# Blanking every place of the sorted buffer during attention, in place of one tile behind each expert's last token

## The chip, the cores and the metric

The program runs on one core of one Trainium2 chip. The metric is the time of one execution on the device, in microseconds (us). Engines are named as in the profile: PE is TensorE (PEld its weight loads), DVE is VectorE, ACT is ScalarE, POOL is GpSimd, SP is SyncE. SPq is SP's queue of DMA issues; every transfer of this text that concerns the change is issued there.

## What is computed

One block of a transformer over x of shape (4, 1024, 128), in float32, with a modulation computed from a small input c:

```
h = layernorm(x) * (1 + ca) + sa
x = x + ga * attention(h)          # 16 heads of 8; heads 0-7 causal, heads 8-15 causal within 32 keys
h = layernorm(x) * (1 + cb) + sb
x = x + gb * ffn(h)

ffn(h): logits = h @ w_router.T; each token goes to the one expert of 16 with the largest logit
        masked = sigmoid(logit) * h for that expert
        expert = (up * silu(gate)) @ down[e],  gate, up = split(masked @ gate_up[e])
        result = expert + (silu(h @ w_gate.T) * (h @ w_up.T)) @ w_down.T
```

There are 4,096 tokens. How many go to one expert is known only at run time.

## The kernel before, in words

There are four stages. **Setup** (to about 80 us) computes the modulation, the norm and the projections, and stores q and k as three bfloat16 parts each, and v, to DRAM. **Attention** (to 378 us) works through 8 units: unit s is batch s // 2 and half of the heads, 4 global ones (G) and 4 local ones (L). Two buffers take units in turn (`NU = 2`). **Dense** (to about 476 us) is the output projection, the second norm, the router, the shared expert, and the sorting of the tokens: each token's scaled row of 129 words (128 values and its own number; 516 bytes) is written to its place in `sorted_d` by POOL's indirect DMAs (line 1329). **Experts** (to 560 us) loads 48 tiles of 128 sorted rows, multiplies, and sends each row back to its token's place in `expert_d`; a last stage adds and stores.

`sorted_d` has one region of 4,096 + 128 places for each expert (`REGION`, 33 tiles of 128 places) and 16 tiles more at its end. An expert's last tile of tokens is rarely full, and the places behind the last token must hold blank rows: zeros, and a row number that lies beyond the tokens. The 16 tiles at the end are blanked by one DMA at line 796, in attention. The places behind each expert's last token are blanked in the dense stage: once the counts are known (`s_freed`, line 1501), SP for 11 experts and ACT for 5 read the first free place from a tile and issue one DMA of 128 rows there (`blank_tails`, lines 1276 to 1282; ACT's are issued ahead of its last two silus, line 1377). SP then waits for these 16 transfers (line 1725) before it loads the expert stage's tiles (line 1731).

**Order in attention.** `plan()` computes one list of steps at build time, and each engine walks this list in order. PE is in-order: for each unit it makes scores twice. The first pass (line 1111 for G, line 1140 for L) feeds only the row maxima, which DVE reduces (lines 944, 956). POOL splits the maxima into three bfloat16 parts (line 830), PE turns them (line 1101), DVE copies them to `m_rows` (line 966), and SP moves them by two small DMAs of 12 KB into three rows of `q_rep`, where the second pass takes them up as part of its contraction (`rows`, line 780). The second pass is `score_g` (line 1023) and `score_l` (line 1054), then ACT's exp (line 910), then the product with the values (lines 1069, 1083). The first `score_g` of a unit waits for that unit's rows: `pe.wait_ge(s_m[G], (s + 1) * ROWS_IN)`.

SP walks the same list. At a unit's last global product (`weigh_g`, the 12th chunk) it issues `load(s + 2, G)`: 15 DMAs for q, k and v of the unit that takes this buffer next (lines 151, 156). At the last local product (`weigh_l`) it issues `load(s + 2, L)`, 15 more. Right behind `load(s + 2, G)` stand, in list order, `rows(s + 1, G)` and `rows(s + 1, L)`, and then `load(s + 2, L)`. Loads are there for units 2 to 7, so for s from 0 to 5.

Of the kernel before, what the change touches and what calls it, by code (L numbers as in the profile page):

```python
# [7 lines left out]
I32 = mybir.dt.int32  # L8
# [4 lines left out]
P = 128  # L13
B, S, E = 4, 1024, 128
TPB = S // P
NT = B * TPB
# [4 lines left out]
NE, F = 16, 256  # L21
# [18 lines left out]
REGION = B * S + P  # L40
RW = E + 1
# [97 lines left out]
def load_unit(sp, work, q_parts_d, k_parts_d, v_d, s_load, s, quad):  # L139

    b, u = s // NU, s % NU
    cols = slice(b * S, (b + 1) * S)
    pairs = slice(2 * quad, 2 * quad + 2)
    for tile, parts_d, runs in ((q_of(work, u), q_parts_d, Q_RUNS), (k_of(work, u), k_parts_d, K_RUNS)):
        tile = tile.rearrange("p (h s) -> p h s", h=UH // 2)
        heads = parts_d.rearrange("(g p f) i d s -> g f p i d s", p=2, f=2)[u + NU * quad]
        for f in range(2):
            row = f * ROWS
            for i0, i1 in runs:
                end = row + (i1 - i0) * D  # L150
                sp.dma_start(tile[row:end, pairs, :],
                             heads[f, :, i0:i1, :, cols].rearrange("p i d s -> (i d) p s")).then_inc(s_load[u][quad], 16)
                row = end
    vals = v_d[b].rearrange("p (t h w) -> p t h w", t=TPB, h=H)
    h0 = 4 * (u + NU * quad)
    sp.dma_start(values_of(work, u)[:, :, 4 * quad:4 * quad + 4, :], vals[:, :, h0:h0 + 4, :])\
        .then_inc(s_load[u][quad], 16)
# [549 lines left out]
def attention(nc, sem, psum, work, attn_sb, ident, identb, masks, q_parts_d,  # L707
# [42 lines left out]
    s_dense_w, s_dense_steps, s_blank = sem("dense_weights_in"), sem("dense_weights_gated"), sem("blank_rows_out")  # L750
# [23 lines left out]
    def on_sync(sp):  # L774
        def rows(s, quad):
            u = s % NU
            sp.wait_ge(s_mrows[quad], s + 1)
            for f in range(2):
                row = f * ROWS + KS
                sp.dma_start(q_rep[u][row:row + NPART, 2 * quad:2 * quad + 2, :],  # L780
                             m_rows[quad][f * NPART * 2 * TPB:(f + 1) * NPART * 2 * TPB, :]).then_inc(s_m[quad], 16)

        def load(s, quad):
            load_unit(sp, work, q_parts_d, k_parts_d, v_d, s_load, s, quad)

        load(0, L)
        sp.wait_ge(*ready["ones"])
        load(1, G)
        rows(0, G)
        load(1, L)  # L790
        for name, w in (("wo", woT), ("wr", wrT), ("wg", wgT), ("wu", wuT)):
            sp.dma_start(dense_w[name][:, :], w).then_inc(s_dense_w, 16)
        sp.dma_start(dense_w["wd"][:, :, :], wdT.rearrange("(c p) e -> p c e", p=P)).then_inc(s_dense_w, 16)

        sp.wait_ge(s_zero, 3)
        sp.dma_start(sorted_d[NE * REGION:, :].rearrange("(r p) e -> p r e", p=P),
                     dense_w["blank"][:, NE:2 * NE, :]).then_inc(s_blank, 16)

        for kind, s, *which in order[FIRST:]:
            if kind == "turn_m":  # L800
                rows(s, which[0])
            elif kind == "weigh_g" and which[0] == len(CHUNKS) - 1 and s + NU < UNITS:
                if s == 0:
                    for stored in ready["stored"]:
                        sp.wait_ge(*stored)
                sp.wait_ge(s_weigh, weighed(s, which[0]))
                load(s + NU, G)
            elif kind == "weigh_l" and which[0] == TPB - 1 and s + NU < UNITS:
                sp.wait_ge(s_weigh, weighed(s, len(CHUNKS) + which[0]))
                load(s + NU, L)  # L810
        sp.wait_ge(s_blank, 16)
        for quad in (G, L):
            sp.wait_ge(s_m[quad], UNITS * ROWS_IN)

# [382 lines left out]
LATER = 2  # L1197


def dense(nc, sem, psum, x_sb, attn_sb, ident, mod_cols, mod_rows, dense_w, gate_up, down, sorted_d, w_all,  # L1200
# [20 lines left out]
    placed = part(4 * NE).rearrange("p (t e) -> p t e", t=4)  # L1221
    pick_b = part(4 * NE // 2).bitcast(BF16).rearrange("p (t e) -> p t e", t=4)
    lower, added = part(NE), part(NE)
    before, ones = part(P // 2).bitcast(BF16), part(P // 2).bitcast(BF16)
    token = part(NT)
    rows = [part(4 * RW).rearrange("p (t e) -> p t e", t=4) for _ in range(2)]


    free_row, free_i, first_row, steps_of = part(NE), part(NE).bitcast(I32), part(NE), part(NT)
    tri16 = part(NE * NE).rearrange("p (e f) -> p e f", e=NE)  # L1230
    count, tiles, ends = part(NE), part(NE), part(NE)
    cmp = part(NE * NT)
# [1 line left out]
    expert_f, start_f, row_f = part(1), part(1), part(1)  # L1234

    s_ew = sem("expert_weights_in")
    s_tc, s_t, s_freed, s_tail = sem("table_constants"), sem("table_steps"), sem("free_rows_ready"), sem("tails_blank")
    s_columns, s_turned = sem("table_columns_ready"), sem("table_columns_turned")
    s_c = sem("dense_constants_made")
    s_table = sem("table_rows_ready")  # L1240
    s_aT, s_attnT, s_y = sem("attn_turned"), sem("attnT_ready"), sem("attn_projected")
    s_x2 = sem("x2_ready")
# [9 lines left out]
    s_rows, s_pos = sem("rows_scaled"), sem("places_ready")  # L1252
    s_scat = [sem("even_rows_sorted"), sem("odd_rows_sorted")]
    HALVES = 2 * B

    ON_SP = 11
    tile = [slice(t * P, (t + 1) * P) for t in range(4)]
    shape = [P, 4, NE]

# [14 lines left out]
            for c in range(2):  # L1274
                step(b, c)

    def blank_tails(eng, of):

        eng.wait_ge(s_freed, 1)
        for e in of:  # L1280
            row = eng.value_load(free_i[0:1, e:e + 1], min_val=0, max_val=NE * REGION - P)
            eng.dma_start(sorted_d[bass.ds(row, P), :], dense_w["blank"][:, e, :]).then_inc(s_tail, 16)

    def on_sync(sp):
        w_e = w_all.rearrange("p (e w) -> p e w", e=NE)
        sp.dma_start(w_e[:, :, 0:2 * F], gate_up.rearrange("e h f -> h e f")).then_inc(s_ew, 16)
        for f in range(2):
            sp.dma_start(w_e[:, :, 2 * F + f * E:2 * F + (f + 1) * E],
                         down[:, f * P:(f + 1) * P, :].rearrange("e p h -> p e h")).then_inc(s_ew, 16)
        blank_tails(sp, range(0, ON_SP))  # L1290

    def on_gpsimd(pool):
        small = dict(allow_small_or_imprecise_dtypes=True)
# [40 lines left out]
    def on_scalar(act):  # L1334
# [64 lines left out]

        over_halves(act, step)  # L1400
        for m in range(HALVES - LATER, HALVES):
            first = ON_SP + 3 * (m - HALVES + LATER)
            blank_tails(act, range(first, min(first + 3, NE)))
            silu_of(m)

    def on_vector(dve):
# [53 lines left out]
        def step(b, c):  # L1460
# [37 lines left out]
            if not exists(b, c, 1):  # L1498

                place_rows(b, c)  # L1500
                dve.tensor_copy(free_i, free_row).then_inc(s_freed, 1)

            if n >= LATER:
                multiply(n - LATER)
# [51 lines left out]
    def on_tensor(pe):  # L1556
# [117 lines left out]
        for m in range(HALVES - LATER, HALVES):  # L1674
# [7 lines left out]
                mm.then_inc(s_turned, 1)  # L1682
            down_of_shared(m)

    return on_sync, on_gpsimd, on_scalar, on_vector, on_tensor, dict(rows=s_scat, tails=s_tail, table=s_table, weights=s_ew, placed=s_freed, added=s_x2)


def experts(nc, sem, psum, ident, sorted_d, expert_d, w_all, expert, tile_row, part, ready):
# [33 lines left out]
    def on_sync(sp):  # L1722
        for s in ready["rows"]:
            sp.wait_ge(s, 64 * B)
        sp.wait_ge(ready["tails"], 16 * NE)
        sp.wait_ge(ready["table"], 1)
        for c in range(ET):
            if c >= TILES_IN:
                sp.wait_ge(s_back[c % 4], 16 * ((c - TILES_IN) // 4 + 1))
            row = sp.value_load(tile_row[0:1, c:c + 1], min_val=0, max_val=NE * REGION + NE * P - P)  # L1730
            sp.dma_start(h_in[c % TILES_IN], sorted_d[bass.ds(row, P), :]).then_inc(s_in[c % TILES_IN], 16)
# [188 lines left out]
```

## Time and profile before

| | |
|---|---|
| time, median of 3 runs | 581.82 us (578.89 to 585.79) |
| the profiled execution, its own time | 581.35 us |
| its span in the trace | 579.6 us |
| mean granted clock of TensorE | 0.922 |
| PE busy | 494.8 us (85% of the span) |
| DVE, ACT, POOL busy | 388.9, 317.2, 182.8 us |
| DMA | 51.37 MB in 63,531 packets, mean 89 GB/s |
| of it SP's queue (q1) | 57,600 packets, 43.45 MB, 28.5% of 16 engines' span |

"Busy" is the time in which an engine has an instruction in work. The share of DMA is over 16 DMA engines, each of which takes packets one after the other. Times in rows are counted from the start of the span.

### The profile page before, as it was taken

How to read it: one execution, taken by the hardware profiler on the slowest of the kernel's cores; microseconds unless marked ns; L12 is line 12 of the kernel's file. 1: busy time of each engine (PE TensorE's matmuls, PEld its weight loads, DVE VectorE, ACT ScalarE, POOL GpSimd, SP SyncE). 2: the span in 40 equal slices, each digit the busy share in tenths (PEclk: the TensorE clock that was granted, in tenths of full speed). 3: DMA queues.
4: the chain of work that ended last, by engine and by line, in shares of the span. 5: the costliest groups of instructions: out<-in, count | busy, mean ns of one | idle time of the engine just before them, and what ended most of it. 6: DMA issues, size and time to landing. Idle time of an engine off the chain costs nothing. (4 is left out here: it accounts for less than half of the span.)

```text
span 579.6 us, 15879 instructions
## 1 busy us (share of the span) xinstructions
PE 494.8 (85%) x6108; PEld 300.6 (52%) x6108; DVE 388.9 (67%) x943; ACT 317.2 (55%) x530; POOL 182.8 (32%) x270
## 2 busy tenths in 40 slices
PE   2787949999999999999999998867998779999900
PEld 1454423553544535446455452455676549999800
DVE  6797956958778596795886940057687446666507
ACT  1666006758587585775757759624666214555500
POOL 7444950010000101001000055025454504777704
PEclk9989557999999999999999999977999898999965
DMA  7069737043330423303324000085100223333127
GB/s 190 10 205 311 236 89 156 7 91 60 78 78 11 91 54 78 78 3 81 74 63 92 1 8 1 1 307 151 33 25 32 81 63 85 96 94 85 45 79 221
DMA packets 63531, 51.37 MB, mean 89 GB/s; under 512 B 24657, under 2 KB 48209, under 8 KB 63457
## 3 DMA queue, kind: packets, MB, share of 16 engines
q1 hardware_dynamic: 57600, 43.45, 28.5%
q0 software_dynamic: 2592, 5.33, 3.0%
q10 hardware_dynamic: 3264, 1.58, 1.0%
q8 instruction: 49, 0.80, 0.6%
q14 instruction: 26, 0.20, 0.1%
HBM read 31.82 MB, written 18.12 MB: 86 GB/s over the span
## 5 line engine op out<-in xcount | busy, mean ns | idle before, releaser
L910 ACT ACTIVATE work<-psum 128x1024 f32<-128x1024 f32 (+2 forms) x224 | 187.3, 872 | 117.3 <-PE psum L1033 55.7
L944 DVE TENSOR_REDUCE work<-psum 128x1 f32<-128x512 f32 (+3 forms) x320 | 179.8, 629 | 20.7 <-PE psum L1119 19.5
L1111 PE MATMUL psum<-work 56*128 56x512 bf16 (+3 forms) x384 | 101.0, 348 | 2.4 <-DVE psum L929 2.0
L1069 PE MATMUL psum<-work 128*9 128x512 f32 (+3 forms) x768 | 80.6, 493 | 0.3 <-ACT work L924 0.3
L830 POOL TENSOR_TENSOR work<-work 128x32 bf16<-128x32 f32 x16 | 4.0, 251 | 237.9 <-DVE work L950 198.0
L1023 PE MATMUL psum<-work 59*128 59x512 bf16 (+3 forms) x384 | 70.2, 331 | 2.6 <-ACT work L910 2.2
L1111 PEld LDWEIGHTS psum<-work 56*128 56x128 bf16 x384 | 29.8, 95 | 74.6 <-DVE work L944 65.1
L1738 POOL DMA_INDIRECT expert_d<-work x48 | 49.9, 1039 | 42.9 <-ACT work L1765 24.6
L1818 PE MATMUL psum<-work 128*128 128x128 f32 x384 | 51.9, 279 | 1.3 <-DVE work L1783 1.3
L981 DVE RECIPROCAL work<-psum 128x16 f32<-128x16 f32 x32 | 8.1, 254 | 61.8 <-PE psum L1094 61.8
L1818 PEld LDWEIGHTS psum<-work 128*128 128x128 f32 x384 | 47.8, 196 | 1.5 <-ACT work L1752 1.5
L1116 PE MATMUL psum<-mask_qk,halves 64*128 64x128 bf16 x256 | 43.3, 228 | 0.0
L1119 PE MATMUL psum<-mask_qk,halves 64*128 64x64 bf16 x256 | 38.8, 195 | 0.0
L1783 DVE COPY work<-work 128x768 f32 x48 | 26.9, 561 | 15.9 <-issue 15.6
L1329 POOL DMA_INDIRECT sorted_d<-work x32 | 31.3, 978 | 14.3 <-issue 10.9
L1759 ACT ACTIVATE work<-psum 128x256 f32<-128x256 f32 x48 | 18.5, 386 | 29.4 <-PE psum L1818 29.4
L1023 PEld LDWEIGHTS psum<-work 59*128 59x128 bf16 x384 | 24.6, 94 | 16.3 <-ACT work L910 10.7
L1033 PE MATMUL psum<-mask_kq,halves 64*128 64x128 bf16 x256 | 33.0, 216 | 0.0
L1048 PE MATMUL psum<-mask_lk,halves 64*128 64x320 bf16 x256 | 31.5, 300 | 0.2 <-ACT work L910 0.2
L1083 PE MATMUL psum<-work 128*9 128x160 f32 (+2 forms) x576 | 29.7, 283 | 2.2 <-ACT work L924 1.3
L1029 PE MATMUL psum<-mask_kq,halves 64*128 64x64 bf16 x256 | 30.6, 192 | 0.0
L1827 PE MATMUL psum<-work 128*128 128x128 f32 x192 | 29.8, 278 | 0.5 <-DVE work L1790 0.5
(193 smaller groups left out, 892.2 us busy)
## 6 DMA issues: line engine op xcount, KB each, us to landing
work<-q_parts_d SPq DMA_DIRECT2D x64, 64.0 KB
work<-gate_up_dram SPq DMA_DIRECT2D x1, 4096.0 KB, 14.6
work<-sorted_d SPq DMA_DIRECT2D x48, 64.5 KB, 1.9
q_parts_d<-work SPq DMA_DIRECT2D x12, 256.0 KB, 3.8
k_parts_d<-work SPq DMA_DIRECT2D x12, 256.0 KB, 3.9
work<-q_parts_d SPq DMA_DIRECT2D x32, 96.0 KB
work<-k_parts_d SPq DMA_DIRECT2D x32, 96.0 KB
v_d<-work SPq DMA_DIRECT2D x4, 576.0 KB, 5.3
```

Source lines behind the costliest of these rows:

```text
L910: act.activation(dst, src, ACT.Exp).then_inc(s_exp, 1)
L944: dve.tensor_reduce(maxes[G][:, SIDE[h], first:first + by * (count - 1) + 1:by], bank[:, 0:count * cols].rearrange("p (c k) -> p c k", c=c ...
L1023: mm = pe.matmul(bank, k_rep[u][products(f, KM), p, kb * P:(kb + 1) * P], q_rep[u][products(f, KM), p, q0:q0 + w], start=j == 0, stop=not ...
L1033: mm = pe.matmul(bank[:, 0:P], masks["halves"][side(f), 1, :], masks["kq"][side(f)].rearrange("p a c -> p (a c)"), start=False, stop=True, ...
L1048: pe.matmul(psum[:, 2 * (n % 2) + f, 0:2 * BAND].rearrange("p (c q) -> p c q", c=2), masks["halves"][side(f), a, :], masks["lk"][side(f), ...
L1069: mm = pe.matmul(psum[32 * h:32 * h + VW, OUT, q0 - half * HALF:HALF], v_u[u][:, kb, h, :], probs[(s * STEPS + c) % NPROBS][:, SIDE[h], 0: ...
L1111: mm = pe.matmul(bank[:, to:to + cols], q_rep[u][products(f), p, qt * P:(qt + 1) * P], k_rep[u][products(f), p, k0:k0 + cols], start=to == ...
L1116: pe.matmul(diagonal, masks["halves"][side(f), 0, :], masks["qk"][side(f)].rearrange("p a c -> p (a c)"), start=False, stop=False, skip_gr ...
L1119: mm = pe.matmul(diagonal[:, ROWS:P], masks["halves"][side(f), 1, :], masks["qk"][side(f), 0, :], start=False, stop=True, skip_group_check ...
L1329: pool.indirect_dma_start(sorted_d[:, :], bass.IndirectOffsetOnAxis(ap=pos[c][:, t:t + 1], axis=0), rows[c][:, t, :], None).then_inc(s_sca ...
L1738: pool.indirect_dma_start(expert_d[:, :], bass.IndirectOffsetOnAxis(ap=h_in[c % TILES_IN][:, E:E + 1].bitcast(I32), axis=0), y_out[c % 4], ...
L1818: mm = pe.matmul(psum[:, 3 + c % 2, f * P:(f + 1) * P], w_tile[c % 4][:, f * P:(f + 1) * P], h_inT[c % 4], start=True, stop=True)
```

## The change

All 16 regions of `sorted_d` are blanked whole in attention. `blank(2)` issues two DMAs on SP, one for each of two experts; each writes 33 tiles x 128 rows = 4,224 rows of 516 bytes (2.18 MB) from one column of the tile `blank`, which is read 33 times over. `blank(2)` stands behind each `load`, until all 16 experts are done: behind `load(s + 2, G)` and `load(s + 2, L)` for s = 0 to 3, eight calls. In all 67,584 rows, 34.9 MB. The transfers for the places behind the last tokens (`blank_tails`), their semaphore, the copy that turned the free places into integers and SP's wait for them go.

```diff
@@ attention, on_sync @@
+        blanked = [0]
+
+        def blank(experts):
+
+            for e in range(blanked[0], min(blanked[0] + experts, NE)):
+                sp.dma_start(sorted_d[e * REGION:(e + 1) * REGION, :].rearrange("(r p) w -> p r w", p=P),
+                             dense_w["blank"][:, e:e + 1, :].broadcast_to([P, REGION // P, RW])).then_inc(s_blank, 16)
+            blanked[0] = min(blanked[0] + experts, NE)
+
         for kind, s, *which in order[FIRST:]:
             if kind == "turn_m":
                 rows(s, which[0])
...
                 sp.wait_ge(s_weigh, weighed(s, which[0]))
                 load(s + NU, G)
+                blank(2)
             elif kind == "weigh_l" and which[0] == TPB - 1 and s + NU < UNITS:
                 sp.wait_ge(s_weigh, weighed(s, len(CHUNKS) + which[0]))
                 load(s + NU, L)
-        sp.wait_ge(s_blank, 16)
+                blank(2)
+        assert blanked[0] == NE
+        sp.wait_ge(s_blank, 16 * (NE + 1))
@@ dense @@
-    def blank_tails(eng, of):
-
-        eng.wait_ge(s_freed, 1)
-        for e in of:
-            row = eng.value_load(free_i[0:1, e:e + 1], min_val=0, max_val=NE * REGION - P)
-            eng.dma_start(sorted_d[bass.ds(row, P), :], dense_w["blank"][:, e, :]).then_inc(s_tail, 16)
...
-        blank_tails(sp, range(0, ON_SP))
...
-            first = ON_SP + 3 * (m - HALVES + LATER)
-            blank_tails(act, range(first, min(first + 3, NE)))
             silu_of(m)
...
-                dve.tensor_copy(free_i, free_row).then_inc(s_freed, 1)
+                dve.sem_inc(s_freed, 1)
@@ experts, on_sync @@
-        sp.wait_ge(ready["tails"], 16 * NE)
         sp.wait_ge(ready["table"], 1)
```

## Rows read from the trace of the kernel before

**Rows 1.** The page: busy time, share of the span, instructions.
```profile
PE 494.8 (85%) x6108; PEld 300.6 (52%) x6108; DVE 388.9 (67%) x943; ACT 317.2 (55%) x530; POOL 182.8 (32%) x270
```

**Rows 2.** Stretches of attention: length, busy (count) by engine, PEclk, DMA share, GB/s.
```profile
104.00:140.00 36.00, 35.84 (x616) 17.87 (x611) 27.65 (x55) 24.16 (x32) 2.49 (x10) 1.00 0.32 63
...
212.00:248.00 36.00, 35.22 (x597) 17.59 (x594) 27.19 (x55) 24.55 (x32) 2.48 (x10) 1.00 0.27 63
```

**Rows 3.** Waits of PE's weight loads, 104 to 378 us: total, times, longest.
```profile
PEld psum L1111 <- DVE work L944: 53.0, 91, 0.9
...
PEld psum L1023 <- DMA work<-work: 0.5, 2, 0.3
```

**Rows 4.** Timeline of SP's queue: start, length, line, transfer, count (merged).
```profile
92.49 0.47 SPq L796 DMA_DIRECT2D sorted_d<-blank  x1
93.00 3.55 SPq L780 DMA_DIRECT2D work<-work  x2
114.44 2.88 SPq L151 DMA_DIRECT2D work<-q_parts_d  x6
...
120.80 7.17 SPq L780 DMA_DIRECT2D work<-work  x4
128.00 2.54 SPq L151 DMA_DIRECT2D work<-q_parts_d  x6
...
150.51 2.42 SPq L151 DMA_DIRECT2D work<-q_parts_d  x6
...
222.63 2.42 SPq L151 DMA_DIRECT2D work<-q_parts_d  x6
...
260.65 2.42 SPq L151 DMA_DIRECT2D work<-q_parts_d  x6
```

**Rows 5.** Timeline of DVE and PEld around the start of unit 1's second pass.
```profile
120.06 0.21 DVE L966 COPY work<-psum 96x128 bf16<-96x128 bf16 x1
...
124.57 0.10 PEld L1023 LDWEIGHTS psum<-work 59*128 59x128 bf16 x2 [0.27 <-DMA work<-work]
```

**Rows 6.** Line 796's transfer: issue to landing (KB, us); stretches as in Rows 2.
```profile
sorted_d<-blank SPq DMA_DIRECT2D x1, 1032.0 KB, 8.8
...
93.60:95.60 2.00, 2.00 (x44) 1.11 (x39) 1.84 (x4) 1.51 (x2) 0.00 (x0) 1.00 1.11 300
95.60:98.60 3.00, 2.85 (x32) 0.84 (x27) 2.93 (x5) 2.46 (x4) 0.00 (x0) 1.00 1.22 168
...
93.60:101.20 7.60, 7.45 (x93) 2.57 (x91) 7.37 (x14) 6.23 (x8) 0.00 (x0) 1.00 0.83 153
```

**Rows 7.** Line 780, 85 to 130 us: min/median/max ns; packets, 92.9 to 96.6, 97.6 to 100.
```profile
L780 SPq DMA_DIRECT2D work<-work x6: 697/714/2284, 93.0 to 127.3; - x6
...
DMA packets 1746, 0.95 MB, mean 257 GB/s; under 512 B 32, under 2 KB 1745, under 8 KB 1745
...
DMA packets 433, 0.19 MB, mean 78 GB/s; under 512 B 117, under 2 KB 433, under 8 KB 433
```

**Rows 8.** DMA busy tenths, 128 to 140 us, in 40 slices of 0.3 us.
```profile
DMA  0014747677795987787657769999860000000000
```

**Rows 9.** After PE's wait at 73 to 81 us: stretch as in Rows 2; mean ns.
```profile
82.00:93.00 11.00, 10.13 (x191) 4.99 (x191) 3.74 (x7) 3.45 (x4) 1.24 (x5) 0.50 0.48 124
...
L1023 PE MATMUL psum<-work 59*128 59x512 bf16 (+1 forms) x8 | 2.2, 558 | 0.9 <-ACT work L910 0.9
...
L1023 PE MATMUL psum<-work 59*128 59x512 bf16 x15 | 3.8, 380 | 0.0
```

**Rows 10.** Timelines and waits around the removed transfers of the dense stage.
```profile
454.26 1.28 ACT L1377 ACT_TABLE_LOAD   x1
...
455.66 11.76 SPq L1282 DMA_DIRECT2D sorted_d<-blank  x11
...
SPq L1725 <- DMA sorted_d<-blank: 1.8, 1, 1.8
...
470.03 0.37 SPq L1731 DMA_DIRECT2D work<-sorted_d  x1
...
475.70 0.38 PE L1809 MATMUL psum<-ident,work 128*128 128x128 f32 x2
```

More of the change, by code:

```diff
@@ L1226, in dense @@
     rows = [part(4 * RW).rearrange("p (t e) -> p t e", t=4) for _ in range(2)]
-    free_row, free_i, first_row, steps_of = part(NE), part(NE).bitcast(I32), part(NE), part(NT)
+    free_row, first_row, steps_of = part(NE), part(NE), part(NT)
     tri16 = part(NE * NE).rearrange("p (e f) -> p e f", e=NE)
@@ L1236, in dense @@
     s_ew = sem("expert_weights_in")
-    s_tc, s_t, s_freed, s_tail = sem("table_constants"), sem("table_steps"), sem("free_rows_ready"), sem("tails_blank")
+    s_tc, s_t, s_freed = sem("table_constants"), sem("table_steps"), sem("free_rows_ready")
     s_columns, s_turned = sem("table_columns_ready"), sem("table_columns_turned")
@@ L1254, in dense @@
     HALVES = 2 * B
-    ON_SP = 11
     tile = [slice(t * P, (t + 1) * P) for t in range(4)]
@@ L1683, in on_tensor @@
             down_of_shared(m)
-    return on_sync, on_gpsimd, on_scalar, on_vector, on_tensor, dict(rows=s_scat, tails=s_tail, table=s_table, weights=s_ew, placed=s_freed, added=s_x2)
+    return on_sync, on_gpsimd, on_scalar, on_vector, on_tensor, dict(rows=s_scat, table=s_table, weights=s_ew, placed=s_freed, added=s_x2)
 def experts(nc, sem, psum, ident, sorted_d, expert_d, w_all, expert, tile_row, part, ready):
```

## The prediction

> **What bounds the kernel now.** I read the busy times of the page first: PE works 85% of the span [rows 1]. Stretches of attention, the stage that the change touches, show more: in 36 us PE is busy 35.8 and 35.2 us at a granted clock of 1.00, and the 16 DMA engines are busy only 27 to 32% of the time [rows 2]. So PE sets the pace there, and whatever makes PE wait lengthens the kernel. The waits of its weight loads say what PE waits for now: DVE's maxima, 53 us in 91 short pieces, and for the small DMA of row maxima 0.5 us in all, twice [rows 3]. That last row looks like nothing, and is the one that matters. The timeline shows why it is small: unit 1's maxima are copied by DVE at 120.06, SP issues their DMA at 120.80, and PE begins the second pass at 124.57, having waited 0.27 us for it [rows 4, 5]. The DMA arrives just in time; there is no slack. SP issues it late because it stands behind load(2, G), whose 15 DMAs take SP from 114.44 to 120.80 [rows 4].
>
> **What the change adds on that path.** Between load(s + 2, G) and rows(s + 1, G) now stand two transfers of 4,224 rows each, 8,448 packets of 516 bytes or 4.36 MB, on the same queue. SP's time for issuing them is nothing (0.47 us for line 796's [rows 4]). What counts is whether the 12 KB DMA behind them has to wait until they are through, and how long they take.
>
> Does it wait? The trace has one case of just this form, line 796's transfer: 2,048 packets of 516 bytes, the same direction, the same order of rows, issued at 92.49, with line 780's DMAs right behind at 93.00. The first of these held SP's queue 2,284 ns where 698 to 714 is usual, and its 96 packets of 256 bytes (12 KB twice, in rows of 256) are not among the few packets under 512 bytes up to 96.6 (32, about as many as DMAs end with), but are among the 117 from 97.6 to 100, when line 796's traffic ends [rows 7]. So the queue is first in, first out for each DMA engine, and I take it that rows wait for all that was issued before them.
>
> How long does it take? Line 796's transfer starts at 300 GB/s, falls to 168 within 2 us and stays there; its whole stretch with the thin tail is 153, and 1,032 KB take 8.8 us from issue to landing [rows 6]. A transfer four times as long runs mostly at the settled rate, so I take 168 GB/s: 4.36 MB / 168 GB/s = 25.9 us for one blank(2), called B below. Bounds: at 300 GB/s B is 14.5 us; at 8.8 us for each 2,048 rows it is 36.3 us. Below 14.5 nothing in the rows goes.
>
> The Trainium skill speaks against so long a transfer: "DMA: Bandwidth & Descriptors", section "Specifications", puts the least size for line rate at 512 B, which 516 passes, and the share of HBM of one core at 358 GB/s, by which B would be an estimated 12.2 us and the whole change some 34 us. The rows settled at 168 GB/s under this very shape disagree with it, so it stands only beside the sum.
>
> **The sum, unit by unit.** Let R be the time at which a unit's second pass can start.
> First unit touched: load(2, G) is issued at 114.44. A load's traffic lasts 9.3 us from its issue (128.0 to 137.3, slices 2 to 30 of 0.3 us [rows 8]), so it is through at 123.7; then B, then 0.8 us for the rows themselves: R1 = 150.4, where it was 124.57. **+25.8 us.** PE has nothing to do meanwhile: the list is in order, and the product that releases load(2, L), weigh_l, stands behind this score.
> Then the cycle repeats. From R to the issue of the next load(L) 3.4 us (124.57 to 128.00 [rows 4, 5]); its traffic 9.3; blank(2) behind it, B; by then, 38.6 us after R, PE has long passed the point of load(s + 3, G), which it reaches 26 us after R (124.57 to 150.51 [rows 4, 5]), so this load is drained or issued at once when the queue gets free: its issue time, 6.4 us (114.44 to 120.80 [rows 4]), stands for it; B again; 0.8 for the rows. Together 19.9 + 2B = 71.7 us, where the load(G) issues of before are 36.06 us apart (114.44, 150.51, ..., 222.63, three cycles [rows 4]). So in these units DMA, not PE, is the bound: **+35.6 us each, three times (units 2, 3, 4), 107 us.**
> Then load(5, L) with the last blank(2), and load(6, G) without one: R5 = R4 + 3.4 + 9.3 + B + 6.4 + 3.7 (the rows' own time as before, 120.80 to 124.5) = R4 + 48.7, against 38.0 us (222.63 to 260.65 [rows 4]): **+10.7 us.** After that nothing is left to blank.
> This is 25.8 + 107 + 10.7 = 143.5 us, and 8 us more or less for each us of B.
>
> **TensorE's clock.** PE stands still five times, for 11 to 36 us. After its wait at 73 to 81 us it ran at 0.50, which is the level of 1.2 GHz, from 82 to 93 us, and score matmuls took 558 ns in place of 380 [rows 9]. In the four units whose wait for DMA comes next, only the 3.4 us up to the issue of load(L) count, since later PE work hides under the blanks; 47% of 3.4 us is 1.6 us, 6.4 in all. After R5 PE is the bound again: up to 11 us at the lower level cost up to 5 us, I take 4. **+10 us.** Bounds: 3 and 15.
>
> **What the change takes away.** SP's 11 transfers of 455.66 to 467.4, ACT's 5, and SP's wait of 1.8 us for them [rows 10]. Without them SP could load expert tiles some 2 us before 470.03. But PE takes up the first tile only at 475.70, when its shared-expert work is done, and loads need about 2 us; that work is the cover, and SP stays ahead through the stage at 1.1 us a tile. On ACT the silu behind the blanks waits for its table load (454.26 to 455.54 [rows 10]) anyway. I cost all this at 0; bounds: a gain of 2 us, a loss of 0. The wait for the blanks at attention's end costs nothing: the last is through at R4 + 38.6, which is 150.4 + 3 x 71.7 + 38.6 = 404 us, some 125 us ahead of the new end of attention. If that cover were gone, it would be at most one B.
>
> **Sum:** 581.35 (this execution's own time, 0.5 below the median of 581.82, which I let go) + 143.5 + 10 = **735 us.**
>
> **The rivals.**
> *The settled rate is better.* If a long transfer returns to the fresh rate of 300 GB/s, B = 14.5: +14.4, a cycle of 48.9 (+12.8 three times), nothing for R5 (queue free before PE comes), +5 for the clock: 58 us, 639 us. For it: the first 2 us. Against: 3 us at 168 that show no recovery [rows 6]. With B between 14.5 and 19.6 the time lies between 639 and 680. Chance 0.09.
> *The rate falls further.* With 33 tiles for one partition in place of 16 and no end in sight, B = 36.3: 143.5 + 8 x 10.4 + 15 = 242, 823 us. For it: the rate went down, not up, with length; DMAs split unevenly over 16 engines, and the slowest decides. Above 790: chance 0.08.
> *Rows are not held, and the kernel is not slower.* If the DMA engines took line 780's packets beside the blanks (each engine in turn from both), R would stay at 124.57; the 67,584 packets would fill the 68 to 73% of DMA time that is idle [rows 2], and only the tail's saving would be left: 579.5 to 581 us, not slower. It decides at one place, the landing of rows behind a blank: within 3.8 us of the issue it holds, at some 8 us for 1 MB ahead it doesn't. For it: much idle DMA time. Against: rows 7, and the blanks alone would need 208 us of DMA at 168 GB/s between 121 and 244 us, so that later loads would come late even then. Chance 0.03.
> *The change doesn't blank 33 tiles*, because a source read 33 times over is moved in a cheaper way: also near 581. The packets would be missing from SP's queue. I see no reason for it: 0.01, within the case above.
>
> **How the numbers follow.** Forecast 0.80, better rate 0.09, worse rate 0.08, not held 0.03. The range takes B from 19.6 us (+19.5, +23 three times, +4.4, +6: 680 us) to 33 us (143.5 + 8 x 7.1 + 10: 792, so 790): 680 to 790. Against a bound of 1%, about what a measurement can tell from no change: faster 0.01, within 1% 0.02, slower 0.97.
>
> **What would show each step.** SP's queue: 67,584 packets more, 125,000 in all, some 35 MB more written. PE: waits of L1023 (or its weight load) for the DMA of `work`, one of some 25 us and three of some 30 to 35, then one of 10, and no more after. Load(G) issues near 114, 176 to 184 and then 72 us apart. DMA busy near full from 120 to 400 us, at about 168 GB/s while blanks run. Attention ending near 530 in place of 378; stages behind it as long as before, SP's first expert load about 2 us earlier relative to them. The prediction would be wrong at its root if rows landed 4 us after their issue with a blank ahead, and wrong in size if blanks ran above 220 or below 130 GB/s.

## The result, and the profile after

The changed kernel takes **715.24 us** (4 runs, 710.81 to 716.98) where the kernel before takes 581.72 us: a ratio of 1.228, 95% interval 1.218 to 1.237. It is slower by some 133 us. The profiled execution took 713.62 us, with a span of 711.8 us and a mean granted clock of 0.826 (0.922 before). Forecast were 735 us and a range of 680 to 790, so the measured time is 20 us below the forecast and inside the range.

The page of the changed kernel, its busy times, slices and packets:

```profile
PE 523.8 (74%) x6108; PEld 314.9 (44%) x6108; DVE 390.2 (55%) x942; ACT 318.6 (45%) x530; POOL 182.5 (26%) x270
...
PE   4888599159706950795099999998789987899930
...
DMA  6379352969995999499949613100370001233207
...
DMA packets 129066, 85.18 MB, mean 120 GB/s; under 512 B 24656, under 2 KB 113744, under 8 KB 128992
```

PE has four holes between slice 6 and slice 20, and DMA is full around each. Where blanks run, the share of DMA in the stretches below is above 1 (1.24): the packets that the profile records for one DMA engine overlap there, so "one after the other" in the section on the time before is not exact. The packets are 129,066 in place of 63,531: the 67,584 of the regions more, the 2,048 of the tails less. DVE, ACT and POOL did the work that they did before [rows 1]; PE is busy 29 us longer with the same 6,108 matmuls, at a mean granted clock of 0.826 in place of 0.922.

What PE's weight loads waited for from 104 to 510 us (line, what ended the wait, total us, times, longest), the changed kernel:

```profile
PEld psum L1035 <- DMA work<-work: 97.1, 5, 25.6
PEld psum L1123 <- DVE work L956: 53.4, 92, 0.9
PEld psum L1152 <- issue: 17.0, 32, 4.0
```

Line 1035 is line 1023 of before, the first score of the second pass; line 1123 is 1111, line 1152 is 1140. The wait for the small DMA of row maxima has gone from 0.5 us to 97.1 [rows 3]; the wait for DVE's maxima is the same 53. The five waits, from the timeline of PE's weight loads, are:

```profile
151.10 0.11 PEld L1035 LDWEIGHTS psum<-work 59*128 59x128 bf16 x2 [24.57 <-DMA work<-work]
...
219.46 0.10 PEld L1035 LDWEIGHTS psum<-work 59*128 59x128 bf16 x2 [24.24 <-DMA work<-work]
...
288.65 0.10 PEld L1035 LDWEIGHTS psum<-work 59*128 59x128 bf16 x2 [25.55 <-DMA work<-work]
...
356.42 0.11 PEld L1035 LDWEIGHTS psum<-work 59*128 59x128 bf16 x2 [22.36 <-DMA work<-work]
...
401.85 0.10 PEld L1035 LDWEIGHTS psum<-work 59*128 59x128 bf16 x2 [0.34 <-DMA work<-work]
```

Four real ones and one that is nothing. These are the times R1 to R5 of the prediction. The queue of SP between the first two shows where they come from:

```profile
123.72 8.88 SPq L804 DMA_DIRECT2D sorted_d<-blank  x2
132.64 22.98 SPq L780 DMA_DIRECT2D work<-work  x4
155.66 2.55 SPq L151 DMA_DIRECT2D work<-q_parts_d  x6
...
161.68 8.53 SPq L804 DMA_DIRECT2D sorted_d<-blank  x2
179.55 6.25 SPq L151 DMA_DIRECT2D work<-q_parts_d  x6
...
189.88 12.76 SPq L804 DMA_DIRECT2D sorted_d<-blank  x2
202.69 21.29 SPq L780 DMA_DIRECT2D work<-work  x4
```

The rows' DMAs are issued by 132.64 and PE gets them at 151.10. To account for the 132 us by stage, both traces are divided at the issues of load(L) (line 151) and at the first load of expert weights. Columns are as in rows 2: length, busy by engine, PEclk, DMA share, GB/s. The changed kernel:

```profile
155.66:224.02 68.36, 40.64 (x612) 19.65 (x610) 27.52 (x53) 25.47 (x33) 2.49 (x10) 0.72 1.04 161
...
361.59:404.90 43.31, 42.02 (x616) 20.47 (x615) 28.22 (x58) 25.24 (x32) 2.49 (x10) 0.87 0.95 153
404.90:508.32 103.42, 98.29 (x1554) 46.12 (x1553) 57.79 (x119) 73.89 (x95) 18.69 (x33) 1.00 0.14 34
508.32:711.80 203.48, 156.01 (x1084) 133.24 (x1084) 123.62 (x357) 84.83 (x220) 97.43 (x104) 0.85 0.31 94
```

The same stretches of the kernel before:

```profile
128.00:163.85 35.85, 35.70 (x609) 17.71 (x607) 27.31 (x54) 25.15 (x33) 2.49 (x10) 1.00 0.31 63
...
237.10:274.15 37.05, 37.01 (x616) 18.47 (x615) 28.38 (x59) 25.24 (x32) 2.49 (x10) 1.00 0.26 61
274.15:377.58 103.43, 98.31 (x1554) 46.17 (x1552) 57.82 (x119) 73.86 (x95) 18.68 (x33) 1.00 0.14 34
377.58:579.60 202.02, 152.59 (x1084) 129.87 (x1084) 123.74 (x358) 84.80 (x220) 97.77 (x104) 0.88 0.34 100
```

From the start to the first of these load(L) issues the changed kernel is 27.7 us longer (155.66 against 128.00), of which 2.5 were there before the first blank (load(2, G) at 116.94 against 114.44 [rows 4]), so the first wait costs 25.2. The three cycles that follow take 68.4, 69.2 and 68.4 us against 35.9, 36.1 and 37.1: 96.8 together. The fifth unit costs 6.3 (43.3 against 37.05), the rest of attention nothing (103.42 against 103.43), the stages behind it 1.5, at a clock of 0.85 against 0.88. Sum: 2.5 + 25.2 + 96.8 + 6.3 + 0 + 1.5 = 132.3 us, the difference of the spans.

### The profile page after: what moved, and what is told of

Same layout as the page of the kernel before. It is cut to its first block and busy times, and to the rows that moved or that the text cites. A ratio compares the mean times of both kernels' runs of the same rounds, so it can differ in the third digit from the quotient of the medians.

```text
span 711.8 us, 15794 instructions
## 1 busy us (share of the span) xinstructions
PE 523.8 (74%) x6108; PEld 314.9 (44%) x6108; DVE 390.2 (55%) x942; ACT 318.6 (45%) x530; POOL 182.5 (26%) x270
## 2 busy tenths in 40 slices
DMA packets 129066, 85.18 MB, mean 120 GB/s; under 512 B 24656, under 2 KB 113744, under 8 KB 128992
## 5 line engine op out<-in xcount | busy, mean ns | idle before, releaser
L1035 PE MATMUL psum<-work 59*128 59x512 bf16 (+3 forms) x384 | 73.8, 346 | 97.3 <-DMA work<-work 94.7
L1123 PE MATMUL psum<-work 56*128 56x512 bf16 (+3 forms) x384 | 104.3, 357 | 2.1 <-DVE psum L941 1.6
L1035 PEld LDWEIGHTS psum<-work 59*128 59x128 bf16 x384 | 25.0, 95 | 113.1 <-DMA work<-work 97.1
L1737 POOL DMA_INDIRECT expert_d<-work x48 | 49.7, 1035 | 43.3 <-ACT work L1764 24.3
L1817 PE MATMUL psum<-work 128*128 128x128 f32 x384 | 52.0, 280 | 1.3 <-DVE work L1782 1.3
L1128 PE MATMUL psum<-mask_qk,halves 64*128 64x128 bf16 x256 | 46.0, 239 | 0.0
L1131 PE MATMUL psum<-mask_qk,halves 64*128 64x64 bf16 x256 | 41.0, 204 | 0.0
L1095 PE MATMUL psum<-work 128*9 128x160 f32 (+2 forms) x576 | 33.5, 318 | 5.3 <-issue 3.9
L1060 PE MATMUL psum<-mask_lk,halves 64*128 64x320 bf16 x256 | 33.7, 320 | 0.2 <-ACT work L922 0.2
L968 DVE TENSOR_REDUCE work<-psum 128x8 f32<-128x512 f32 x32 | 21.9, 691 | 18.3 <-PE psum L1152 18.1
L1758 ACT ACTIVATE work<-psum 128x256 f32<-128x256 f32 x48 | 18.6, 387 | 29.4 <-PE psum L1817 29.4
```

Source lines behind the costliest of these rows:

```text
L1035: mm = pe.matmul(bank, k_rep[u][products(f, KM), p, kb * P:(kb + 1) * P], q_rep[u][products(f, KM), p, q0:q0 + w], start=j == 0, stop=not ...
L1060: pe.matmul(psum[:, 2 * (n % 2) + f, 0:2 * BAND].rearrange("p (c q) -> p c q", c=2), masks["halves"][side(f), a, :], masks["lk"][side(f), ...
L1095: mm = pe.matmul(psum[32 * h:32 * h + VW, OUT, q0 - half * HALF:q1 - half * HALF], v_u[u][:, kt, 4 + h, :], probs[(s * STEPS + len(CHUNKS) ...
L1123: mm = pe.matmul(bank[:, to:to + cols], q_rep[u][products(f), p, qt * P:(qt + 1) * P], k_rep[u][products(f), p, k0:k0 + cols], start=to == ...
L1128: pe.matmul(diagonal, masks["halves"][side(f), 0, :], masks["qk"][side(f)].rearrange("p a c -> p (a c)"), start=False, stop=False, skip_gr ...
L1131: mm = pe.matmul(diagonal[:, ROWS:P], masks["halves"][side(f), 1, :], masks["qk"][side(f), 0, :], start=False, stop=True, skip_group_check ...
```

## The experiments

Two theories were to be told apart. **Theory A:** the cost is one of place: what stands in SP's queue behind a blank waits for it, PE waits for the rows, and a cycle is as long as its DMA work. **Theory B:** the cost is one of bytes: 34.9 MB written slow down whatever runs beside them, wherever they stand. Later runs ask what sets the time of one blank(2), called B as in the prediction. The experiments were run in three sets: g_only, l_only, spread and both_and_tails in one, after_again, rows_act, neighbours and wide_tails in the second, after_third, the two pitches and wide_tails_spread in the third. Each set ran on another chip of the same kind (numbers 6, 0 and 12); the chip of the changed kernel's first run isn't known. Each set ran the kernel before beside them, and ratios are to that.

**Half of the blanks, behind load(G) alone.** From the kernel before, with its tails; `blank` is defined as in the change:

```diff
...
                 load(s + NU, G)
+                blank(2) if s < 4 else None
...
```

> Eight experts alone are blanked in attention, by blank(2) behind load(s + 2, G) for s = 0 to 3; nothing behind load(s + 2, L). The tail transfers of the kernel before stay, so the output is complete. 17.4 MB, half of the bytes of the change. Theory A (place in the queue: the rows' DMA stands behind the blank and PE waits for it): each of the four waits grows by about one blank(2), 24 to 26 us by the changed kernel's trace, and PE restarts at the lower clock: +94 to +112, 676 to 694 us. Theory B (bytes: DMA engines and memory are slowed by what is written, wherever it stands): half of the change's 133.5 us, about 648 us.

**The other half, behind load(L) alone:** the same line behind `load(s + NU, L)` in its place.

> The mirror: eight experts are blanked behind load(s + 2, L) for s = 0 to 3, nothing behind load(s + 2, G); tails as before. The same 17.4 MB. Theory A: the queue is free again some 37 us after the unit's start, load(G) is drained at 39, rows land at 40 to 41 where 36 us is a unit's length: +4 to +5 us for each of four units, about 600 us (596 to 606). Theory B: as the mirror, about 648 us.

The first took 704.0 us (1.205 of before, 1.196 to 1.214), the second 631.3 (1.081, 1.072 to 1.089); before took 584.5 in this set. The same 17.4 MB cost 120 us at one place and 47 at the other, so bytes alone don't set the cost, and the place does. In the first, PE's wait for the rows is nearly all of it:

```profile
PEld psum L1034 <- DMA work<-work: 110.8, 4, 27.9
```

Both are dearer than Theory A had said (676 to 694, and 596 to 606), and l_only lies nearer to the 648 of Theory B than to its range; no theory's number was met there. Most of the miss is that blanks were slower in this set: the packets of one blank(2) took 27.8 to 29.9 us in g_only and 31.1 to 32.3 in l_only, where the changed kernel's first run has 24.1 to 28.0; that comes back below. One unit of l_only, from one load(L) to the next:

```profile
130.63:179.17 48.54, 39.25 (x607) 18.81 (x605) 27.09 (x53) 25.10 (x33) 2.49 (x10) 0.82 0.96 137
```

It is 8.1 us from the issue of load(L) to the blank's first packet, 32.3 us of blank, and 8.1 us from its end to the next issue of load(L): the unit is again as long as what stands in the queue. The expectation had the rows landing 40 to 41 us after the unit's start. There is something else in this run: PE stood still inside one train of 32 matmuls, where nothing is waited for (timeline of its weight loads):

```profile
209.81 0.23 PEld L1151 LDWEIGHTS psum<-work 56*32 56x32 bf16 x22 [0.22 <-issue]
218.73 0.18 PEld L1151 LDWEIGHTS psum<-work 56*32 56x32 bf16 x10 [8.69 <-issue]
```

Whether such stops added to the 47 us isn't settled. More on them in the last section.

**All blanks behind rows(s, L), two in each of 8 units.** From the changed kernel:

```diff
                 rows(s, which[0])
+                if which[0] == L:
+                    blank(2)
...
                 load(s + NU, G)
-                blank(2)
...
                 load(s + NU, L)
-                blank(2)
```

> All 34.9 MB as in the changed kernel and on the same queue, without tails, but blank(2) stands behind rows(s, L) in each of the 8 units, right after the rows that PE waits for, in place of behind the loads of four units. Theory A: the blank runs from 2 to 28 us of a unit of 36, load(L) by 31, load(G) by 36, rows land at 37 to 38: 1 to 2 us for each of seven units, 582 to 600 us. Theory B: no gain on the changed kernel, 705 to 720 us.

It took 677.1 us (1.159, 1.149 to 1.169): 66 us less than the changed kernel took when it was run again in the next set, so place matters here too, but 77 more than I had allowed. The waits for rows are gone but for one of 6.2 us. What replaced them is the local maxima's wait for their load, which now stands behind the blank:

```profile
PEld psum L1141 <- DMA work<-v_d: 58.8, 6, 12.2
```

One of its units, from one load(L) to the next:

```profile
151.03:200.19 49.16, 39.89 (x610) 18.95 (x606) 27.58 (x54) 25.41 (x34) 2.49 (x10) 0.86 0.91 134
```

A unit takes 49 us, with DMA busy 91% of it. I had counted 26 us for the blank and 8 for the two loads behind it; the blank's packets took 30.8 us (143.56 to 174.36), and 18.6 us passed until the next blank's first packet. The two loads and the rows fill them one after the other. This is Theory A with sizes that I got wrong. It also shows that place alone doesn't make these blanks free: at 516 bytes a row a blank(2) alone fills 30.8 us, and a unit of 36 us doesn't hold it and the loads.

**The changed kernel with the tails kept.** `blank_tails` and SP's wait for it as before; only the copies of rows 10 come back.

> The changed kernel with the tail transfers of the kernel before kept: all regions blanked in attention, and the tile behind each last token blanked once more in the dense stage. It prices the part that the change takes away. My forecast: that part is covered by PE's shared-expert work, so the time is the changed kernel's within 2 us (713 to 717). Rival: the tails lie on the path and the change hid a gain of theirs: 2 us or more above the changed kernel, with PE's first expert tile later by the same amount.

742.8 us, 27 above the changed kernel's 715. But its dense and expert stages were not longer: 201.05 us in this row, 203.48 in the changed kernel's above.

```profile
540.85:741.90 201.05, 152.96 (x1084) 129.70 (x1084) 123.60 (x358) 84.63 (x220) 97.78 (x104) 0.88 0.34 101
```

All of the difference lay ahead of them, where the two kernels are the same. Hence the next run.

**The changed kernel again,** unchanged, in the two later sets.

> The changed kernel itself, on the chip of this call, since the attention stage of both_and_tails was 32 us longer than the changed kernel's while its dense and expert stages were no longer (201.1 us from the first load of expert weights to the end, against 203.5). If the tails cost it (theory C), this run is again near 715 us; if chips differ in the rate at which they take the blanks (theory D), it may lie anywhere from 710 to 745, and its attention stage is that much longer with blank rates near 150 GB/s in place of 180.

> The changed kernel once more, as the yardstick of this call for the two kernels with other row pitches, since it took 715 us in one call and 743 in another. Either of these is expected again, with B, the time of one blank(2), of 24 to 27 us at 715 and 28 to 31 us at 743.

743.4 us (1.273, 1.253 to 1.291) and 747.3 (1.284, 1.271 to 1.297). So the tails cost nothing that shows, and one and the same kernel took 715 us in one set and 743 to 747 in two others, while the kernel before stayed at 582 to 584. A stretch inside the first blank shows what differs; the first row is of the changed kernel's first run, the second of its run again:

```profile
128.00:146.00 18.00, 0.00 (x0) 0.00 (x0) 0.00 (x0) 0.00 (x0) 0.00 (x0) 0.56 1.24 185
```

```profile
127.00:147.00 20.00, 0.00 (x0) 0.00 (x0) 0.00 (x0) 0.00 (x0) 0.00 (x0) 0.52 1.24 155
```

The rate of the blanks is 185 GB/s in one and 155 in the other. Over all eight blanks, B by its packets is 26.5 us in the mean of the first run, 30.3 and 30.4 in the two later ones; by the prediction's 8 us for each us of B this is some 31 us, and 28 and 32 were measured. Whether it is the chip or where the buffer lies in memory, no run here tells.

**The rows' two small DMAs on ACT's queue.** From the changed kernel; `rows` of SP does nothing, its wait and two DMAs stand in `rows_by(eng, s, quad)`, and in ACT's walk through the list:

```diff
...
             kind, s = step[:2]
+            if kind == "turn_m":
+                rows_by(act, s, step[2])
```

> The changed kernel with one thing moved: the two small DMAs of row maxima are issued by ACT at the same place of the list, on ACT's queue, so they no longer stand behind the blanks on SP's. Theory A (queue order): PE's wait for them at the first score matmul, 97 us in 5 pieces in the changed kernel, falls below 15 us. But load(s + 2, G) and load(s + 2, L) still stand behind blanks: 8 x 27 us of blanks and 8 x 6 us of loads from 121 us on end near 385 us, so that load(6, G) comes some 100 to 110 us late: the gain on the changed kernel is only 10 to 30 us, and the waits are now those of the maxima pass for its loads. Theory B (everything slowed by bytes): the wait at the score matmul stays, since the small DMA needs the same busy engines; no gain.

716.2 us (1.226, 1.210 to 1.243), 27 us less than the changed kernel in the same set: within the expected gain of 10 to 30. The waits of PE's weight loads have moved as expected, from the rows to the loads (line 1128 and 1146 are the two maxima passes, line 1040 is the score):

```profile
PEld psum L1128 <- DMA work<-v_d: 78.6, 4, 24.7
...
PEld psum L1146 <- DMA work<-v_d: 16.6, 4, 6.7
...
PEld psum L1040 <- DMA work<-work: 7.8, 4, 3.7
```

The rows need the same 16 DMA engines, full of blanks, and still come in time: it is the queue that held them, not the load on the engines. The Trainium skill says this on "DMA: Bandwidth & Descriptors", section "Queues, rings and completion order": each DMA engine has a ring of its own for each queue, takes one ring's descriptors in order, and goes round the rings. The trace agrees: behind blanks on the same queue the rows were waited for 118 us (after_again), on another queue 7.8, the longest 3.7. The loads still stood behind blanks in this run, and 132 of the 160 us remained; no run moved them as well.

**What sets the rate: neighbours in memory.** The 33 rows of one partition side by side in memory:

```diff
-                sp.dma_start(sorted_d[e * REGION:(e + 1) * REGION, :].rearrange("(r p) w -> p r w", p=P),
+                sp.dma_start(sorted_d[e * REGION:(e + 1) * REGION, :].rearrange("(p r) w -> p r w", p=P),
```

> The changed kernel with the 33 rows that one partition writes laid next to each other in memory, in place of 66 KB apart (row p * 33 + r in place of r * 128 + p); same packets of 516 bytes, same bytes, same places in the queue. If the distance of successive writes sets the rate, blanks run nearer to 300 GB/s and the kernel takes 635 to 670 us. If the size of a packet or its odd length does, the time is that of the changed kernel on this chip within 2%.

**Runs of 16.5 KB.** Tails kept; 32 tiles of each region as 128 long runs, the 33rd as before:

```diff
+                sp.dma_start(sorted_d[e * REGION:e * REGION + 2 * NE * P, :].rearrange("(p r) w -> p r w", p=P),
+                             dense_w["blank"][:, :, :]).then_inc(s_blank, 16)
...
```

> Both_and_tails with 32 of the 33 tiles of each region written as one run of 16.5 KB for each partition, from a tile that holds 32 blank rows side by side, and the 33rd tile as before. Same bytes, same places in the queue, 128 long runs in place of 4,096 packets of 516 bytes. If the price is that of small packets (or of odd edges between them): about 290 GB/s as for the 4 MB of expert weights in 14.6 us, a blank(2) of 15 to 16 us, a cycle of about 45 us for 36, 625 to 645 us. If the price is that of bytes written: as the changed kernel on this chip.

**Rows of 512 bytes, 512 apart, and rows of 516 bytes, 576 apart.** Tails kept; the rows go to a spare tensor of 128 or 144 words a row in place of `sorted_d`, at the changed kernel's places in the queue. The first leaves out the row number. The diff of the first:

```diff
+        spare_d = nc.dram_tensor("spare_d", [NE * REGION, 128], F32, kind="Internal").ap()
...
+                sp.dma_start(spare_d[e * REGION:(e + 1) * REGION, :].rearrange("(r p) w -> p r w", p=P)[:, :, 0:E],
+                             dense_w["blank"][:, e:e + 1, :].broadcast_to([P, REGION // P, RW])[:, :, 0:E]).then_inc(s_blank, 16)
```

> The kernel before with its tails, and at the places of the changed kernel 67,584 rows of 512 bytes written to a spare tensor whose rows are 512 bytes apart (in place of 516 bytes, 516 apart), same order, same distance of about 66 KB between successive packets. If rows that start and end at odd addresses are the price (each write shares a line of memory with its neighbours): packets back to 28 to 30 ns, B of 15 to 17 us, 625 to 650 us. If the number of packets or their small size is the price: as the changed kernel of this call, within 3%.

> The same with rows of 516 bytes that start 576 bytes apart in the spare tensor, so that no two rows share a piece of 64 bytes, but each row's last 4 bytes are a piece on their own. If sharing with the neighbour row is the price: as pitch512, 625 to 650 us. If an incomplete last piece is the price: as the changed kernel of this call, within 3%.

| the rows are written as | rate inside the first blank | time | ratio to before |
|---|---|---|---|
| 516 B, neighbours one after the other | 125 GB/s | 798.6 us | 1.367 (1.354 to 1.381) |
| 516 B, 516 apart (the change, same two sets) | 155, 154 | 743.4, 747.3 | 1.273, 1.284 |
| 516 B, 576 apart | 234 | 671.4 | 1.153 (1.144 to 1.162) |
| 512 B, 512 apart | 293 | 644.8 | 1.108 (1.098 to 1.117) |
| runs of 16.5 KB | 388 | 628.4 | 1.076 (1.065 to 1.087) |

The rates are the last column of these rows, in the order of the table without its second line, all from stretches in which PE waits for the first blank:

```profile
127.00:147.00 20.00, 0.00 (x0) 0.00 (x0) 0.00 (x0) 0.00 (x0) 0.00 (x0) 0.55 1.24 125
```

```profile
126.00:142.00 16.00, 0.00 (x0) 0.00 (x0) 0.00 (x0) 0.17 (x1) 0.42 (x2) 0.59 1.24 234
```

```profile
125.00:137.00 12.00, 0.00 (x0) 0.00 (x0) 0.00 (x0) 0.00 (x0) 0.00 (x0) 0.56 0.97 293
```

```profile
125.00:135.00 10.00, 0.70 (x10) 0.15 (x8) 0.00 (x0) 0.70 (x1) 0.83 (x4) 0.69 0.94 388
```

Places in the queue are the same throughout, bytes are too (34.9 MB, and 34.6 with rows of 512), and the time follows the rate. Four bytes less for a row, and rows 512 apart, give nearly the double rate with packets of the same number, so the number of packets isn't the price. What is left is how rows lie in memory. A row of 516 bytes at a pitch of 516 starts and ends at odd places, that is, not at multiples of 64 bytes counted from the tensor's start; a row of 512 at a pitch of 512 does neither. Rows that share no piece of 64 bytes with a neighbour but end in a piece of 4 bytes lie between, and neither of the two expectations for 576 was met; it fits that the sharing and the incomplete end both cost. That odd edges are the price is the simplest reading, and it isn't shown alone: the pitch also sets how far apart successive packets land (128 rows: 66,048, 65,536 and 73,728 bytes), and the two pitches were written to another tensor. No run holds these fixed. That the time goes by B through the prediction's steps shows in two of these runs: by their packets B is 15.2 us in the mean with rows of 512 and 12.0 with the long runs, for which the steps give some 63 and 40 us over the kernel before, and 61 and 45 were measured. Neighbours one after the other, which I had thought might help, are the worst. For the runs of 16.5 KB the time was as expected (625 to 645) and B was not: its packets took 11.1 to 12.4 us, where I had said 15 to 16. The Trainium skill ("DMA: Bandwidth & Descriptors", section "Specifications") puts the least size for line rate at 512 B. The traces don't bear this out: rows of 512 B at even starts reached 293 GB/s, three quarters of the 388 of the long runs, and rows of 516 B at odd ones 125 to 185. The same section's 358 GB/s is half of what a stack of HBM gives to its two cores; this program on one core reached 388 in the last row of the table, and the measurement decides.

**The cheap form at the good place.** Runs of 16.5 KB, tails kept, two experts behind rows(s, L) in each of 8 units:

> Wide_tails (runs of 16.5 KB, tails kept, all 34.9 MB) with blank(2) behind rows(s, L) of each of 8 units in place of behind the loads of four. B was 11.3 us in wide_tails. Theory A: a unit of 36 us has about 20 us of DMA work, no unit waits for its rows more than 1 us, and the time is that of the kernel before within 1%: 581 to 590 us. Theory B (bytes cost whatever their place): as wide_tails, 628 us.

583.99 us (8 runs) against 583.91 in the same set: 1.000, 0.995 to 1.005. All 34.9 MB are written and nothing is lost. Attention of this run, and its wait for the rows:

```profile
104.00:382.00 278.00, 271.44 (x4495) 133.43 (x4494) 189.76 (x381) 192.72 (x246) 32.12 (x89) 1.00 0.57 174
```

```profile
PEld psum L1037 <- DMA work<-work: 0.6, 2, 0.3
```

DMA is busy 57% of the stage where it was 27 to 32% [rows 2], the clock stays at 1.00, and the wait is what it was before [rows 3]. This settles Theory B: where the queue gives the blanks a gap that they fit into, their bytes cost nothing. That holds for the long runs; rows of 516 bytes at the same place cost 93 us (spread), since they don't fit. It doesn't beat the kernel before, since what it could save was off the path.

## Why the prediction was right, and where it was not

**PE as the bound, and rows arriving just in time: held.** The wait that rows 3 and 5 show at 0.3 us is the one that grew.

**Rows held behind a blank: held.** The first unit was forecast at +25.8 us and 1.6 for the clock, and measured at 25.2 with both. Rows_act is the proof, g_only and l_only the test of place. That SP's time for issuing the blanks is nothing did not hold: its queue shows 8.3 to 12.8 us for the two DMAs (8.88 at 123.72 above), and it cost nothing only because the blanks' packets took longer still.

**Rate: right by luck in part.** 168 GB/s was taken from line 796's settled stretch. In the changed kernel the packets of one blank(2) took 24.1 to 28.0 us, 155 to 181 GB/s, 26.5 us in the mean for the 25.9 forecast, and the first ran at 185 in its middle; in later sets it was 154 or 155. The rate of the one transfer in the trace told the mean well, but I didn't allow for its changing between sets. With 30 us in place of 25.9 for B the prediction's own sum says 768, and 743 to 747 were measured.

**The cycle: mis-sized by 5 us.** I had 71.7 us for it and 1.6 for the clock, 73.3; it took 68.7 in the mean of three. By the blanks' packets and the rows above, the terms are:

| term of the cycle | forecast | measured, mean of three |
|---|---|---|
| load(L), issue to the blank's first packet | 9.3 | 7.7 |
| first blank(2) | 25.9 | 27.3 |
| load(G), to the next blank's first packet | 6.4 | 2.8 |
| second blank(2) | 25.9 | 26.1 |
| the rows, to PE's start | 0.8 | 0.0 |
| up to load(L), with the clock | 5.0 | 4.8 |

The terms that failed are the loads, 5.2 us of 15.7. The blanks' first packets move beside the last of load(L). And load(G) was booked with its full issue time of 6.4 us. SP had issued it from 179.55 to 189.88, while the blanks were still draining (the queue's rows above): it was already there when the engines came free, and only 2.3 to 3.1 us passed until the next blank began. The text said "drained or issued at once" and then took the number of the second. The blanks themselves were 1.5 us dearer together, which hid part of the miss. The rows started PE 0.6 us ahead of the blank's last packet in one of the three cycles, and 0.2 and 0.5 behind it in the others. The unit with the last blank cost 6.3 us for 10.7, by the same term: load(G)'s 6.4 us vanished, and its blank took 28.0.

**The waits as a sign: three of four too long, and the last one absent.** One wait of some 25 us, three of 30 to 35 and one of 10 were to be seen. Seen were 24.6, 24.2, 25.6, 22.4 and 0.3. A cycle is 32.3 us longer in the mean, and its wait only some 24: in the rest PE was busy longer (40.6 us in the first cycle's row above, 35.7 in the kernel before) at the lower clock, or stood in the stops of the last section. The sum did hide this work under the blanks, rightly, but the forecast of the waits left it out. A wait at one place is not the whole price of a stage.

**The clock: right where it was hidden, wrong where it was not.** PE restarts at 0.50 after each wait, the level of 1.2 GHz, and the 3.4 us up to load(L) became 4.6 (151.10 to 155.66): +1.2 in three units and 1.8 in the fourth, 1.6 forecast. The rest of its slow work vanished under the blanks. The 4 us booked after R5 didn't come: there was no wait before R5 (0.34 us) and the clock stood at 1.00. Of 10 us forecast some 5 came.

**The part taken away at 0: held within the scatter, too large in a detail.** The dense and expert stages took 199.5 to 203.5 us in the six traces without tails and 200.6 to 203.1 in the eight with them, with means of 201.6 and 201.9, so whatever the tails cost is too small to be told here. SP's first tile load was to come 2 us earlier. It came 90.7 to 92.9 us after the stage's start without tails (92.9 in the changed kernel's first run) and 92.1 to 93.4 with them: about 1 us earlier in the mean. Part of the gain went to another wait, the one for the table (waits of SP, and the timeline of its queue, changed kernel):

```profile
SPq L1725 <- DVE work L1553: 77.2, 1, 77.2
```

```profile
601.17 1.53 SPq L1730 DMA_DIRECT2D work<-sorted_d  x2
```

Together: 735 - 2 (first unit, 25.2 for 25.8 and 1.6 of clock) - 15 (three cycles, 96.8 for 106.9 and 4.8 of clock) - 4 (fifth unit) - 4 (clock behind R5) + 4 (start and last stages, in no step of mine) = 714, where the profiled execution took 713.6.

## What to carry to other kernels

When a queue carries both a large transfer and a tiny one that an in-order engine waits for, look at the tiny one's wait in the trace: if it arrives just in time, each microsecond put ahead of it in the queue is a microsecond on the path, however idle the DMA engines are on average. Put bulk right behind the last urgent transfer, or the urgent ones on the other queue, and then check what stands behind the bulk next. Before moving work into idle DMA time, price it at the settled rate of the same row shape; rows of 516 bytes at a pitch of 516 ran here at about half the rate of rows of 512 at a pitch of 512, and runs of 16.5 KB at more than double the rate of the former.

## What the runs showed of the hardware that I had not expected

**The lie of rows in memory.** 516-byte rows at a pitch of 516 bytes ran at 125 to 185 GB/s, 512-byte rows at 293, and runs of 16.5 KB at 388; the table above has the pitches between.

**One kernel, two times.** The changed kernel took 715, 743 and 747 us in three sets of runs, with the kernel before within 582 to 584 in all of them; the rate of its blanks differed. Within one set the runs agree (710.8 to 717.0 in the first), so more runs of the same set wouldn't have shown it.

**PE stopped in the middle of a train.** With blanks in flight, PE stopped up to 8.7 us between two of 32 small matmuls that wait for no semaphore. In the changed kernel this is the row with "issue" of line 1152 (17.0 us in 32 pieces, the longest 4.0); the same line had 6.3 us in 28 pieces, none over 0.2, in the kernel before, and again in wide_tails_spread. In l_only, a packet of 16 KB of the queue of instructions was under way in the stop from 210 to 219 us:

```profile
q8 instruction: 1, 0.02, 3.7%
```

The columns are packets, MB and the share of 16 engines' time, from 213.5 to 217.5 us. This packet lasted 2.4 us where 0.9 to 1.5 is usual in the kernel before, and PE went on 2 us after its end. The seven other stops of more than 2.5 us without a semaphore wait, four in l_only and three in the changed kernel, ended 1.4 to 2.0 us behind such a packet too. While PE stands in its long waits for the rows, no such packet comes: there is none between 123.9 and 152.4 us, nor between 194.9 and 221.0, in the changed kernel. I take it that PE's own instructions came late because they share the DMA engines with the blanks. That is argued from these coincidences; no run was made to test it.
